# Another order of the same pieces of work on four engines of a two-layer network

## The diff under test

Only the lists in ORDER change; every instruction, buffer and semaphore stays. In "turn": PE takes A3a ahead of u0, and f1 to f4 ahead of C2; ACT and DVE take their parts of C1, C2, D4t, SD and others later or earlier to match; POOL takes Zf ahead of G11, B8 and D6, where D6 stood ahead of Zf, and it takes the scatters G0 and G2 to G6 between the units' scalings (u). "second", "last_but_one" and "last" get similar shifts.

```diff
--- before.py
+++ after.py
@@ -344,30 +344,30 @@
                 "pool": """A3p A5n A6n C2v C2h Zf""",
             },
             "second": {
-                "pe": """A2 u0 u1 A3a A3b u2 u3 A4a A4b u4 u5 A5 u6 u7 u8 u9 u10 u11 u12 u13 u14 u15 C1 B6c B6b C2 f0 f1 f2 f3 C2v f4 Z1k f5 f6 f7 Z1v Z1q B8 Z2""",
-                "act": """A2 u0 u1 u2 u3 u4 u5 u6 u7 u8 u9 u10 u11 u12 u13 u14 B6a C1 B6b f0 C2 f1 f2 C2v f3 f4 f5 f6 Z1k f7 Z1v Z1q Z2""",
-                "dve": """u0 u1 A3p u2 u3 A4y u4 u5 u6 u7 A5n u8 u9 A5o u10 u11 A6n u12 A6o B6b f0 C1 f1 C2 f2 f3 f4 f5 f6 Zk f7 Zq B8""",
-                "pool": """u1 A3p u2 u3 u4 u5 u6 u7 A5n u8 u9 u10 u11 u12 A6n C2v C2h Zf B8""",
+                "pe": """A2 u0 A3a u1 A3b u2 u3 A4a A4b u4 u5 A5 u6 u7 u8 u9 u10 u11 u12 u13 u14 C1 u15 B6c B6b C2 f0 f1 f2 f3 f4 C2v f5 Z1k f6 f7 Z1v Z1q B8 Z2""",
+                "act": """A2 u0 u1 u2 u3 u4 u5 u6 u7 u8 u9 u10 u11 u12 u13 u14 B6a C1 B6b f0 f1 C2 f2 C2v f3 f4 Z1k f5 Z1v f6 Z1q f7 Z2""",
+                "dve": """u0 u1 A3p u2 u3 A4y u4 u5 u6 u7 A5n u8 u9 u10 A5o u11 A6n u12 A6o B6b C1 f0 C2 f1 f2 f3 f4 f5 Zk f6 f7 Zq B8""",
+                "pool": """u1 A3p u2 u3 u4 u5 u6 u7 A5n u8 u9 u10 u11 A6n u12 C2v C2h Zf B8""",
             },
             "turn": {
-                "pe": """u0 A3a u1 D1 A3b u2 D2k u3 D2x D2q u4 D3 u5 A4a A4b u6 u7 u8 A5 D4 u9 u10 S0 u11 S1 D4l u12 S2 u13 u14 SDa u15 B6c B6b SDb C1 f0 C2 f1 D5 f2
-                        f3 C2v f4 Z1k f5 f6 f7 Z1v Z1q B8 Z2""",
-                "act": """u0 D1 u1 D2k u2 u3 u4 u5 u6 u7 u8 D4 u9 u10 S0 u11 S1 u12 D4m S2 u13 u14 B6a B6b C1 f0 C2 f1 f2 f3 C2v f4 f5 f6 f7 Z1k Z1v Z1q Z2""",
-                "dve": """u0 u1 u2 A3p u3 D2v D2w u4 u5 D3n u6 A4y u7 D3o u8 u9 u10 A5n S0 u11 S1 u12 D4m A5o S2 A6n D4t A6o B6b C1 SD f0 D4k C2 f1 D5p f2 f3 f4 D4w
+                "pe": """A3a u0 A3b D1 u1 u2 D2k u3 D2x u4 D2q u5 D3 A4a A4b u6 u7 u8 A5 D4 u9 u10 S0 u11 S1 u12 D4l S2 u13 u14 SDa u15 B6c B6b SDb C1 f0 f1 f2 f3 f4
+                        C2 D5 f5 C2v f6 Z1k f7 Z1v Z1q B8 Z2""",
+                "act": """u0 D1 u1 D2k u2 u3 u4 u5 u6 u7 u8 D4 u9 u10 S0 u11 S1 D4m u12 S2 u13 u14 B6a B6b f0 f1 C1 f2 f3 C2 f4 C2v f5 f6 Z1k f7 Z1v Z1q Z2""",
+                "dve": """u0 u1 u2 A3p u3 D2v u4 D2w u5 D3n u6 A4y u7 D3o u8 u9 u10 A5n S0 u11 u12 S1 D4m A5o S2 A6n A6o B6b D4t f0 SD C1 f1 D4k f2 C2 D5p D4w f3 f4
                         f5 f6 f7 Zk Zq D5h B8""",
-                "pool": """u1 u2 G0 A3p G1 u3 u4 u5 D3n u6 u7 u8 u9 u10 u11 A5n u12 G2 A6n G3 G4 G5 C2v G6 G7 G8 G9 G10 G11 C2h D6 Zf B8""",
+                "pool": """G0 u1 u2 G1 u3 A3p u4 G2 u5 u6 D3n u7 G3 u8 G4 u9 G5 A5n u10 u11 u12 G6 A6n G7 G8 C2v G9 G10 C2h Zf G11 B8 D6""",
             },
             "last_but_one": {
-                "pe": """D1 u0 u1 D2k D2x u2 D2q u3 D3 u4 u5 u6 u7 D4 u8 S0 u9 u10 S1 u11 D4l u12 S2 u13 u14 u15 B6c B6b SDa SDb f0 f1 f2 D5 f3 f4 f5 f6 f7 L8""",
-                "act": """D1 u0 D2k u1 u2 u3 u4 u5 u6 u7 D4 u8 S0 u9 u10 S1 u11 u12 u13 D4m u14 S2 B6a B6b f0 f1 f2 f3 f4 f5 f6 f7""",
-                "dve": """u0 u1 D2v u2 D2w u3 u4 D3n u5 u6 D3o u7 u8 u9 S0 u10 S1 u11 u12 D4m S2 B6b D4t SD D4k f0 f1 D5p f2 D4w f3 D5h f4 f5 f6 f7 L8_0 L8_1""",
-                "pool": """u1 G0 G1 u2 G2 u3 G3 u4 D3n u5 G4 u6 u7 u8 G5 u9 G6 u10 G7 u11 u12 G8 G9 G10 G11 D6 H0 LB_0 H1 H2 H3 LB_1""",
+                "pe": """D1 u0 u1 D2k D2x u2 D2q u3 D3 u4 u5 u6 u7 D4 u8 S0 u9 u10 S1 u11 D4l u12 S2 u13 u14 SDa u15 B6c B6b SDb f0 f1 f2 f3 D5 f4 f5 f6 f7 L8""",
+                "act": """D1 u0 D2k u1 u2 u3 u4 u5 u6 u7 D4 u8 S0 u9 u10 S1 u11 u12 D4m S2 u13 u14 B6a B6b f0 f1 f2 f3 f4 f5 f6 f7""",
+                "dve": """u0 u1 D2v u2 D2w u3 u4 D3n u5 u6 D3o u7 u8 S0 u9 u10 u11 S1 u12 D4m S2 B6b D4t SD f0 D4k f1 D5p f2 D4w f3 f4 f5 D5h f6 f7 L8_0 L8_1""",
+                "pool": """G0 G1 u1 G2 u2 u3 u4 G3 D3n u5 u6 u7 u8 G4 G5 u9 u10 G6 u11 G7 u12 G8 G9 G10 G11 D6 H0 H1 LB_0 H2 LB_1 H3""",
             },
             "last": {
                 "pe": """E1_0 E2k_0 E2x_0 E1_1 E2q_0 E2k_1 E3_0 E2x_1 E2q_1 E4_0 E3_1 E4l_0 E4_1 E4l_1 E5_0 S0 S1 E5_1 DTb S2 SDa SDb""",
                 "act": """E1_0 E2k_0 E1_1 E2k_1 E4_0 E4m_0 E4_1 E4m_1 S0 S1 S2""",
                 "dve": """E2v_0 E2w_0 E3n_0 E2v_1 E3o_0 E2w_1 E3n_1 E4m_0 E3o_1 E4t_0 E4k_0 E4m_1 E5p_0 E4t_1 E4k_1 E5h_0 E5p_1 DTa DTb E5h_1 DTe S0 S1 S2 D4w SD""",
-                "pool": """H4 H5 H6 H7 ED_0 H8 H9 H10 ED_1 H11 D6""",
+                "pool": """H4 H5 H6 ED_0 H7 H8 H9 ED_1 H10 H11 D6""",
             },
         }
         LAG = {"Z": -1, "A": 0, "C": 0, "B": 1, "D": 2, "G": 3, "H": 2, "E": 2, "L": 1}
```

## What the kernel has to compute

```python
x = layernorm(x + hyena(x))      # projections, short convolution, long convolution by FFT, gate, projection
x = layernorm(x + mlp(x))        # 16-head causal attention gives a rank-16 modulation of a gated MLP, F = 1024
x = layernorm(x + gated_cumsum(x))   # k*v, running sum over tokens, times q, projection
x = layernorm(x + moe(x))        # router over 64 experts, top 6, shared expert, routed experts
```

## Baseline

| | before |
|---|---|
| median of 3 runs | 1024.6 us (1022.74 to 1025.17) |
| the profiled execution, its own time | 1024.6 us |
| its span, first to last instruction | 1022.8 us |
| PE busy | 946.3 us (93%) |
| DVE / POOL / ACT busy | 611.9 / 466.0 / 339.6 us |
| PE share of the chain that ended last | 28% (the list of lines starts with those of the routed experts) |
| one steady turn, from one first FFT product to the next | about 76.5 us |

### Its profile

One profiled execution on the slowest core, in us unless ns is written; L12 is line 12 of the kernel. 1 busy time (PEld: TensorE's weight loads), 2 busy tenths in 40 slices (PEclk: granted clock), 3 DMA queues, 4 the chain that ended last, 5 costly groups with the idle time before them and its releaser, 6 DMA issues. The chain is left out here.

```text
span 1022.8 us, 20922 instructions
## 1 busy us (share of the span) xinstructions
PE 946.3 (93%) x6417; PEld 780.9 (76%) x6417; DVE 611.9 (60%) x2200; ACT 339.6 (33%) x1038; POOL 466.0 (46%) x532
## 2 busy tenths in 40 slices
PE   8888999999999999999899799749999999999986
PEld 6667778778778778778778568638888888888874
DVE  4764576676676676676676457635555555555266
ACT  1255363363363363363263171101111111111343
POOL 1243161263463363363363381532666666556622
PEclk9999999999999999999999899888999999999999
DMA  9698991401501401401401410169878797878296
GB/s 361 205 280 161 259 186 41 94 12 57 131 11 66 120 11 65 121 11 62 115 12 63 120 47 19 67 234 346 301 231 331 225 310 226 300 221 302 93 347 219
DMA packets 103416, 163.15 MB, mean 160 GB/s; under 512 B 26978, under 2 KB 77123, under 8 KB 101187
## 3 DMA queue, kind: packets, MB, share of 16 engines
q1 hardware_dynamic: 85890, 113.18, 36.8%
q0 software_dynamic: 12288, 33.96, 9.4%
q10 hardware_dynamic: 5184, 15.36, 4.2%
HBM read 139.19 MB, written 61.87 MB: 197 GB/s over the span
## 5 line engine op out<-in xcount | busy, mean ns | idle before, releaser
L655 POOL TENSOR_TENSOR prob<-prob,rec 128x512 f32<-128x512 f32 x96 | 99.5, 1042 | 96.5 <-DVE rec L1614 95.8
L1298 ACT ACTIVATE prob<-bank,nmx 128x128 f32<-128x128 f32 (+1 forms) x256 | 104.7, 424 | 31.2 <-DVE nmx L1608 30.7
L1608 DVE TENSOR_REDUCE nmx<-bank 128x2 f32<-128x512 f32 (+1 forms) x96 | 65.7, 686 | 52.0 <-PE bank L905 50.4
L687 POOL DMA_INDIRECT x_rows<-x_copy,desti x84 | 83.5, 994 | 20.8 <-issue 20.8
L1291 ACT ACTIVATE probT<-bank 128x512 f32<-128x512 f32 x96 | 57.5, 599 | 46.1 <-PE bank L763 45.4
L965 PE MATMUL bank<-h2T,w_up 128*128 128x256 f32 x256 | 66.4, 382 | 0.1
L1635 DVE SCALAR_TENSOR_TENSOR gs<-gt,bank 128x256 f32<-128x256 f32 x64 | 26.9, 421 | 65.9 <-ACT gt L1320 65.8
L967 PE MATMUL bank<-h2T,w_in 128*128 128x256 f32 x256 | 65.7, 379 | 0.0
L763 PE MATMUL bank<-cst,prob 128*128 128x128 f32 x384 | 59.5, 278 | 4.1 <-ACT probT L1291 2.9
L1320 ACT ACTIVATE gt<-bank 128x256 f32<-128x256 f32 x64 | 24.5, 383 | 99.2 <-PE bank L970 97.5
L763 PEld LDWEIGHTS bank<-cst,prob 128*128 128x128 f32 x384 | 43.2, 143 | 14.8 <-issue 9.1
(11 more groups left out here) (498 smaller groups left out, 2570.8 us busy)
## 6 DMA issues: line engine op xcount, KB each, us to landing
w_in<-in_e_w SPq DMA_DIRECT2D x20, 448.0 KB
w_up<-in_e_w SPq DMA_DIRECT2D x20, 448.0 KB
w_down<-in_e_w SPq DMA_DIRECT2D x20, 448.0 KB
products<-in_e_w SPq DMA_DIRECT2D x20, 448.0 KB
prob<-in_e_w SPq DMA_DIRECT2D x20, 448.0 KB
probT<-in_e_w SPq DMA_DIRECT2D x20, 448.0 KB
actT<-in_e_w SPq DMA_DIRECT2D x20, 448.0 KB
x_rows<-sgt SPq DMA_DIRECT2D x1, 8320.0 KB, 28.5
```

The source lines that it names most:

```text
L655: pool.tensor_tensor(p, p, r, ALU.mult).then_inc(S["b_scaled"], 1)
L687: pool.indirect_dma_start(x_rows, bass.IndirectOffsetOnAxis(ap=desti[:, n:n + 1].bitcast(U32), axis=0), rows[:, n // TOPK, :], None).then_ ...
L1298: i = act.activation(prob[:, u % PROBS, h * w:(h + 1) * w], psum(u % 2, h * w, (h + 1) * w), ACT.Exp, bias=nmx[:, u, h:h + 1], accum_out=s ...
L1608: dve.tensor_reduce(nmx[:, u, 0:512 // w], bank[:, u % 2, :].rearrange("p (h k) -> p h k", k=w), AX, ALU.max, negate=True).then_inc(S["b_m ...
```

## Forecast, written ahead of the run

PE is busy nearly all of a steady turn, so only its idle or slow time counts: 2.2 - 1.0 + 1.7 - 1.4 = 1.5 us a turn, six times 9 us, giving 1015.5 us, range 1006 to 1025 us.

## Timing with the edit

Change in run time: +0.97%.

| | before | after |
|---|---|---|
| median | 1023.67 us of 4 runs (1020.71 to 1025.17) | 1032.91 us of 4 runs (1032.11 to 1034.38) |
| ratio after / before, 95% interval | | 1.0097 (1.0077 to 1.0117) |
| the profiled execution: own time / span | 1024.6 / 1022.8 us | 1032.09 / 1030.3 us |
| PE busy | 946.3 us | 945.7 us |
| DVE busy | 611.9 us | 632.0 us |

The changed kernel is 0.97% slower, about 9 us. PE has the same work in busy time, so it gained idle time; DVE is busy for 20 us longer with the same 2200 instructions. That second fact is the clue: instructions that do the same work became longer. The 14 additions into `seen` went from 2.6 us (14 of 188 ns) to 13.9 us (14 of 991 ns), more than half of the 20 us. The 14 instructions that make `x`, the last step of the MLP's layer norm (L1457), went from 5.1 to 9.8 us, and those that prepare q (L1480, L1485) grew by 3.2 us together.

What follows compares the result with a forecast made beforehand.

Steps and rivals of the forecast that it cites:

- the wait for the fold: Z2 on PE waits for the fold's second half on POOL, 13.5 us in six turns; 2.23 us a turn go.
- new waits (kvT, then exponentials and x2T): On PE after Z2: 1.0 us a turn back for ACT's kvT copy, 1.4 us at the third attention unit.
- a clock that no longer falls: PE behind the fold wait: clock 0.71 over 5.9 us loses about 1.7 us, most returning with a gap half as long.
- the rest of the lists: Beyond the fold and start of a steady turn: stack loads still land in time; other lists valued at nothing.
- the later C2: On PE in the steady turn: shifts the loads of the stacks by some 3 us, which still land in time.
- case for a slower kernel: POOL's scatters between scalings: two a turn reach PE, 2.5 us; six turns lose 6 us, 1031 us; chance of slower 0.11.
- The lists of the ends: The lists other than the steady turn's (second, last_but_one, last): their changes are worth nothing.

## Afterwards

### Why the prediction was wrong

**The outcome and its cause.** The prediction was a gain of 9 us, in a range of 1006 to 1025 us. The changed kernel took 1032.91 us and was 0.97% slower (ratio 1.0077 to 1.0117), because the new order brought two short VectorE (DVE) additions, both inputs in SBUF, into the time in which GpSimd (POOL) subtracts. They took 2.29 us in place of 0.41, the MLP's multiplication behind them came late, and PE's seventh MLP slice stood for 1.5 to 1.7 us in each of six turns, 10.1 us with a short one at the end. With these additions moved behind two more slices, and three small instructions of 0.63 us with them, the kernel was as fast as before, 1023.1 us, ratio 0.9992 (0.9974 to 1.0011). The three small instructions can't carry this: the additions were 1.88 us too long and the wait was 1.71 us, so by an estimate from these rows the additions account for all of it, and 1.1 us of wait would have stayed with only the three moved. What is left of the change with the additions out of the way, the earlier fold with it, came to nothing that can be measured against the old order.

**It is a hold, and not on every instruction.** In the old order, with the additions alone moved beside the subtractions, they grew to 2.09 us a pair, which ended 0.05 us behind the second subtraction. With the additions moved behind two slices, four VectorE instructions with one input in SBUF and one in PSUM ran beside the subtractions and kept their 0.41 to 0.42 us. The Trainium skill has this in "SBUF — State Buffer", section "Who interferes with whom": a DVE instruction with two SBUF inputs contends with a GpSimd instruction that reads SBUF, and whoever comes second is blocked for the whole instruction. The traces agree: in the changed kernel the subtraction started at 411.25 us and the additions at 411.27, and they ended at 413.51 and 413.56; in the old order they started at 406.59 and 406.81 and ended at 408.85 and 408.90.

**A hold costs only where something is due.** Moved into that window in the old order, the same hold cost nothing, ratio 1.0009 (0.9992 to 1.0025): the next tanh came 0.65 us after the additions ended. In the new order a tanh had been waiting since before they began.

**Right: the wait for the fold goes.** The prediction said that GpSimd's fold would be ready before PE asks, and it was: the fold ended at 427.0 us and PE asked for it at 431.0. Five waits of 2.15 to 2.23 us at the starts of turns went.

**Near for one turn, wrong in the count.** For one turn the prediction took 2.2 us of wait gone, 2.4 us back in new waits (kvT, then exponentials and x2T) and 1.7 us from a clock that no longer falls: a gain of 1.5 us, six times, 9 us. With the fold alone moved ahead in the old order the kernel gained 0.41% (ratio 0.9940 to 0.9978), some 4 us (2.3 to 6.1), and a turn went from 76.99 to 75.77 us, 1.2 us. The idle terms held: 2.23 us went, and 0.38 us for kvT, 1.13 for x2, 0.62 for exponentials and 0.41 for a scaled prob came, so PE's idle time in a turn stayed at 3.3 us. In the changed kernel, where A3a follows Z2 directly, the pieces were 0.83 us for kvT, 0.97 for x2 and 1.04 for exponentials, 2.8 us against the 2.4 that were said. In both the start of a turn is held by the layer norm behind the MLP and by the first exponentials, although the fold is early. All that was gained is clock: behind the undivided wait it was 0.71 over 5.9 us, a mean between the levels of 1.2 and 2.4 GHz, and with the idle time in pieces it was 1.00 in the same stretch, so PE's busy time fell by 1.4 us a turn (1.7 was said, by taking all 5.9 us as work, of which PE was busy for 3.67). But it can't be gained six times. Only five of the six waits stood where the change reaches, and in one of these five turns the old kernel had kept its clock at 1.00 and took 75.76 us, the same as with the fold moved. Four times 1.2 us is 4.8 us, near the 4 us measured.

**The step that failed outright: the rest of the lists was valued at nothing.** The prediction followed the later C2 (the q and k products on PE) only to the loads of the stacks. It did not ask what the later C2 and the later router matmuls bring together on DVE and GpSimd. About 10 us of loss lay there, against a gain of 4 us for the fold alone. The changed kernel with its additions moved stood at 0.9992 (0.9974 to 1.0011) and the fold alone at 0.9959 (0.9940 to 0.9978); the intervals overlap, and in the profiled executions the steady turns take 75.7 to 76.1 us in the one and 75.8 in the other. Whether the rest of the new lists costs anything is therefore open.

**A second hold, not tested by itself.** The new order also puts GpSimd's copy of the router's rows beside the last step of the layer norm on VectorE, two instructions with one SBUF tensor as input. They took 1.49 us in place of 0.73, and PE waited 0.97 us for their result. In the run with GpSimd's old order, where the copy stands ahead again, they took 0.73 us and PE waited 0.33. So some 0.6 us a turn may be due to it; that run changed other pieces as well.

**Its case for a slower kernel had about the right time by luck, for the wrong reason.** It named 1031 us, through scatters between GpSimd's scalings that would reach PE, 2.5 us a turn. In the changed kernel PE waits 0.7 us in all for such a scaling. With GpSimd's list of the steady turns put back (fold still first) the kernel got slower, 1046.13 us, since a group of three 1.26 us instructions then stood ahead of a scaling that PE's new list wants earlier, for 2.35 us of wait. What the scatters alone cost was not measured.

**The lists of the ends** were rightly valued at nothing: with only the steady list changed the ratio was 1.0099 (1.0064 to 1.0134), the same as with all of them.

### What to carry to other kernels

When pieces are reordered, lay the new order of every engine side by side and look at which VectorE instructions fall beside GpSimd work, those with two SBUF inputs first; then ask whether a due instruction stands behind them. A wait that ends with one producer is worth only what the next producer leaves: list those that end within a microsecond or two of it before counting it as gain. If idle time can't be removed, breaking one long wait into short ones can still pay through the clock.

### What the runs showed of the hardware

- A VectorE addition of 128x64 bf16 took 0.19 us alone and about 1.1 us beside a GpSimd subtraction of 128x512. The time held is shown as busy time of the addition and not as idle time, so no wait names it: it is found by comparing the mean of the same line in two traces.
- Two inputs in SBUF are not needed for every such case: two TENSOR_SCALAR instructions of 128x256 f32, one SBUF tensor as input, took 0.73 us together and 1.49 us when they began beside a GpSimd copy of 128x528 that took 1.06 us.
- The granted clock did not fall behind every wait of 2.23 us: of the old kernel's four full turns that begin with such a wait three had a mean of 0.98 and took 76.9 to 77.2 us, and one kept 1.00 and took 75.76 us. Nor do shorter pieces keep it for sure: in the changed kernel, with pieces of 0.83, 0.97 and 1.04 us at the start of the turn, it fell in one of four full turns, which took 79.24 us against 77.7 to 77.8.
